# A convolution and normalization kernel: operations moved off VectorE, averages in one f32 matmul, a smaller split of x

## What was changed

The addition of the row sums to the statistics and the low half of the Toeplitz block move from VectorE to GpSimd. The averages go through one f32 matmul of two columns, straight from where the aggregation wrote them, in place of four split columns and their copies; VectorE reads the mean and the variance with single operations. Gain and offset move from GpSimd to VectorE, with one SBUF tensor operand and per-partition scalars, and the shift of the rows to ScalarE. x is split for its first column block alone, so xh and xl have half their size (the second block is multiplied in f32 before and after). The lag of the normalization grows from 9 to 10 steps. Semaphores follow; at the end of the kernel the last rows are shared by VectorE and ScalarE, and the order of the last averages is another (not shown).

```diff
@@ -43,7 +43,7 @@
 LAG_T = 1
 LAG_W, LAG_U, LAG_Z, LAG_RED = 2, 2, 3, 4
 LAG_MEAN = 6
-LAG_SPREAD, LAG_NORM = 7, 9
+LAG_SPREAD, LAG_POWER, LAG_NORM = 7, 9, 10
 
 LAG_LOAD_XT, LAG_LOAD_T, LAG_LOAD_W, LAG_LOAD_X = 1, 3, 3, 5
 LAG_STORE = LOAD_AHEAD + LAG_NORM + 1
...
@@ -157,8 +157,8 @@
 
         xt_sb = sb("xt_sb", [P, XR, IMGS, BLOCKS, SIDE])
         x_sb = sb("x_sb", [P, 4, BLOCKS, PAIR, SIDE])
-        xh = sb("xh", [P, 4, PAIR, BLOCKS, SIDE], F32R)
-        xl = sb("xl", [P, 4, PAIR, BLOCKS, SIDE], F32R)
+        xh = sb("xh", [P, 4, PAIR, SIDE], F32R)
+        xl = sb("xl", [P, 4, PAIR, SIDE], F32R)
         toep_whole = sb("toep_whole", [P, XR, 2, SIDE])
         toep = sb("toep", [P, 2, 2, 2, SIDE], F32R)
         uh = sb("uh", [P, 2, BLOCKS, PAIR, SIDE], F32R)
...
@@ -173,19 +173,15 @@
         products = sb("products", [P, 2, BLOCKS, PAIR, SIDE], mybir.dt.bfloat16)
         red = sb("red", [P, XR, GROUPS])
         stat = sb("stat", [P, XR, GROUPS, 6])
-        mv = sb("mv", [P, XR, 2])
+
+        avg_in = sb("avg_in", [P, XR, 3])
+        neg_mean = sb("neg_mean", [P, XR, 1])
         dev = sb("dev", [P, XR, 1])
-        moment = sb("moment", [P, XR, 1])
-
-
-        to_average = sb("to_average", [P, XR, 4], F32R)
-        averages = sb("averages", [P, XR, 2])
+        spacer = sb("spacer", [P, 1])
         veps = sb("veps", [P, XR, 1])
         rstd = sb("rstd", [P, XR, 1])
         gain = sb("gain", [P, XR, 1])
-        spacer = sb("spacer", [P, 1])
-        centred = sb("centred", [P, XR, GROUPS])
-        shift0 = sb("shift0", [P, XR, GROUPS])
+        offset = sb("offset", [P, XR, 1])
         shift = sb("shift", [P, XR, GROUPS])
 
 
...
             pool.wait_ge(const_ready, 4)
 
+            def shift_means(ms):
+
+                r = ms.ring(XR)
+                wait(pool, red_ready, ms, 2)
+                wait(pool, bn_ready, ms, 2)
+                means = stat[:, r].rearrange("p g (h s) -> p g h s", h=2)[:, :, :, 1]
+                nc.gpsimd.tensor_tensor(means, means, red[:, r].unsqueeze(2).broadcast_to([P, GROUPS, 2]),
+                                        ALU.add).then_inc(shifted, 1)
+
+            def inverse_deviation(vs, reads):
+
+                r = vs.ring(XR)
+                pool.wait_ge(averages_read, reads)
+                nc.gpsimd.tensor_tensor(rstd[:, r], veps[:, r], minus_half[:, :], ALU.pow).then_inc(rstd_ready, 1)
+
             def stage(st):
 
-
-                co = st.trail(LAG_NORM)
-                if starts(co):
-                    r = co.ring(XR)
-                    wait_chan(pool, veps_ready, co, 2)
-                    nc.gpsimd.tensor_tensor(rstd[:, r], veps[:, r], minus_half[:, :], ALU.pow)\
-                        .then_inc(rstd_ready, 1)
-                    wait_chan(pool, rstd_ready, co, 1)
-                    nc.gpsimd.tensor_tensor(gain[:, r], rstd[:, r], chan_value(1, co), ALU.mult)\
-                        .then_inc(gain_ready, 1)
-
-                    wait_chan(pool, averages_ready, co, 1 + ending(co, 4) + ending(co, 2))
-                    nc.gpsimd.tensor_tensor(centred[:, r], red[:, r],
-                                            averages[:, r, 0:1].broadcast_to([P, GROUPS]), ALU.subtract)\
-                        .then_inc(centred_ready, 1)
-                    wait_chan(pool, gain_ready, co, 1)
-                    wait_chan(pool, centred_ready, co, 1)
-                    nc.gpsimd.tensor_tensor(shift0[:, r], centred[:, r],
-                                            gain[:, r].broadcast_to([P, GROUPS]), ALU.mult)\
-                        .then_inc(shift0_ready, 1)
-                    wait_chan(pool, shift0_ready, co, 1)
-                    nc.gpsimd.tensor_tensor(shift[:, r], shift0[:, r],
-                                            chan_value(2, co).broadcast_to([P, GROUPS]), ALU.add)\
-                        .then_inc(shift_ready, 1)
-
+                vs = st.trail(LAG_POWER)
+                if starts(vs) and not ending(vs, 4):
+                    inverse_deviation(vs, vs.channel(2))
+
+                ms = st.trail(LAG_MEAN)
+                if starts(ms):
+                    shift_means(ms)
+
+                ts = st.trail(LAG_T)
+                if starts(ts):
+                    t = ts.ring(2)
+                    wait_chan(pool, th_ready, ts, 1)
+                    nc.gpsimd.tensor_tensor(toep[:, t, :, 1], toep_whole[:, ts.ring(XR)],
+                                            toep[:, t, :, 0].bitcast(F32), ALU.subtract)\
+                        .then_inc(tl_ready, 1)
 
                 if active(st):
                     wait(pool, xh_ready, st, 1)
                     r, h = st.ring(XR), st.half()
-                    nc.gpsimd.tensor_tensor(xl[:, st.slot(4)], xt_sb[:, r, PAIR * h:PAIR * (h + 1)],
+                    nc.gpsimd.tensor_tensor(xl[:, st.slot(4)], xt_sb[:, r, PAIR * h:PAIR * (h + 1), 0],
                                             xh[:, st.slot(4)].bitcast(F32), ALU.subtract)\
                         .then_inc(xl_ready, 1)
 
...
-            run_steps(pool, PAIRS, 2 * UNROLL, LAG_NORM + 1, stage)
+            run_steps(pool, PAIRS, 2 * UNROLL, LAG_MEAN - 3, stage)
+            inverse_deviation(Step(0, PAIRS - 4), CH)
+            shift_means(Step(0, PAIRS - 2))
+            inverse_deviation(Step(0, PAIRS - 2), CH + 2)
 
         @block.scalar
...
                     wait(act, u_done, st, -3)
-                    nc.scalar.activation(xh[:, st.slot(4)], xt_sb[:, r, PAIR * h:PAIR * (h + 1)],
+                    nc.scalar.activation(xh[:, st.slot(4)], xt_sb[:, r, PAIR * h:PAIR * (h + 1), 0],
                                          ACT.Copy).then_inc(xh_ready, 1)
 
                 ts = st.trail(LAG_T)
...
+                    r = no.ring(XR)
+                    wait_chan(act, offset_ready, no, 1)
+                    nc.scalar.activation(shift[:, r], red[:, r], ACT.Identity, bias=offset[:, r],
+                                         scale=gain[:, r]).then_inc(shift_ready, 1)
+                if active(no) and not ending(no, 2):
                     if no.first_of_channel():
                         wait_chan(act, shift_ready, no, 1)
                     r, h = no.ring(XR), no.half()
...
 
-                mm(ps_avg[:, :], ones[:, :], to_average[:, slot], True, True).then_inc(averaged, 1)
+                mm(ps_avg[:, :], ones[:, :].bitcast(F32), avg_in[:, slot, 0:2], True, True)\
+                    .then_inc(averaged, 1)
 
             def stage(st):
 
...
                             o = u_bank(us)[:, h, b, :]
-                            mm(o, xh[:, s, b, 0, rows], toep[:, t, 1, 0, :], True, False)
-                            mm(o, xh[:, s, b, 0, rows], toep[:, t, 1, 1, :], False, False)
-                            mm(o, xl[:, s, b, 0, rows], toep[:, t, 1, 0, :], False, False)
+                            mm(o, xh[:, s, b, rows], toep[:, t, 1, 0, :], True, False)
+                            mm(o, xh[:, s, b, rows], toep[:, t, 1, 1, :], False, False)
+                            mm(o, xl[:, s, b, rows], toep[:, t, 1, 0, :], False, False)
                             last = mm(o[:, P:SIDE], xt_sb[:, r, PAIR * us.half() + b, 1, rows],
                                       toep_whole[:, r, 1, 0:P], False, True)
                     last.then_inc(u_done, 1)
...
                                     par[:, COL_DECAY:COL_DECAY + SIDE].rearrange("p (i n) -> p i n", i=2),
                                     ALU.mult).then_inc(filt_ready, 1)
 
-            def read_averages(slot):
-
-                nc.vector.tensor_reduce(averages[:, slot].unsqueeze(2),
-                                        ps_avg[:, :].rearrange("p (q h) -> p q h", h=2),
-                                        mybir.AxisListType.X, ALU.add).then_inc(averages_ready, 1)
-
-            def add_epsilon(slot):
-
-                nc.vector.tensor_scalar(veps[:, (slot - 1) % XR], averages[:, slot, 1:2], BN_EPS, None,
-                                        ALU.add).then_inc(veps_ready, 1)
+            def read_mean(vs):
+
+                nc.vector.tensor_scalar(neg_mean[:, vs.ring(XR)], ps_avg[:, 1:2], -1.0, None, ALU.mult)\
+                    .then_inc(neg_mean_ready, 1)
+
+            def variance(vs):
+
+                nc.vector.tensor_scalar(veps[:, vs.ring(XR)], ps_avg[:, 0:1], BN_EPS, None, ALU.add)\
+                    .then_inc(averages_read, 1)
 
             def second_moment(vs):
 
                 r, after = vs.ring(XR), (vs.ring(XR) + 1) % XR
-                nc.vector.tensor_scalar(dev[:, r], mv[:, r, 0:1], averages[:, r, 0:1], None,
-                                        ALU.subtract).then_inc(dev_ready, 1)
+                wait_chan(dve, neg_mean_ready, vs, 1)
+                nc.vector.tensor_scalar(dev[:, r], avg_in[:, r, 1:2], neg_mean[:, r], None, ALU.add)\
+                    .then_inc(dev_ready, 1)
                 wait_chan(dve, dev_ready, vs, 1)
```

(171 more changed lines are left out.)

## The program it belongs to

```python
# layer 0: long convolution of every 256 x 256 channel image with an outer product of two filters
k = einsum('ijk,imk->ijmk', hx, hy)          # hx, hy from a small network with sines
x = irfft2(rfft2(x) * rfft2(k))[..., :256, :256] + x * bias[:, None, None]
# layer 1: batch 4, 64 channels, 256 x 256, all f32
scores = einsum('bpsd,bptd->bpst', x, x) / sqrt(256)
y = x + sum(scores * weights[None], axis=-1, keepdims=True)
y_hat = (y - mean(y, (0, 2, 3))) * rsqrt(var(y, (0, 2, 3)) + 1e-5)   # per channel
return y_hat * gamma + beta
```

## Baseline

| what | before |
|---|---|
| time, median of 3 runs | 1053.43 us (1052.99 to 1054.06) |
| span of the profiled execution | 1051.1 us |
| mean granted TensorE clock | 0.994 |
| busy: TensorE / VectorE / ScalarE / GpSimd | 976.6 / 1006.9 / 689.6 / 779.9 us |
| the chain that ended last, by engine | VectorE 79%, issue 14%, TensorE 3% |
| period of one channel (copy of u on ScalarE, 500.03 and 515.91 us) | 15.88 us |
| TensorE waits for ul / for zl, in sum | 33.3 us (62 times) / 14.6 us (69 times) |
| GpSimd xl and zl, one each | 2407 and 2408 ns |
| the low half of the second moment on VectorE, one element | 190 ns |

### Its profile

How to read it: one execution, slowest core, us unless ns; L and a number is a source line. 1 busy time by engine, 2 the same in 40 slices (tenths; PEclk the granted TensorE clock), 3 DMA queues, 4 the chain that set the end, 5 groups by cost and what they waited for, 6 DMA issues and landing times.

```text
span 1051.1 us, 19009 instructions
## 1 busy us (share of the span) xinstructions
PE 976.6 (93%) x5371; PEld 810.1 (77%) x5371; DVE 1006.9 (96%) x2598; ACT 689.6 (66%) x1019; POOL 779.9 (74%) x646
## 2 busy tenths in 40 slices
PE   8999999999999999999999999999999999999994
PEld 6777787787777777777777777777877877877783
DVE  2899999999999999999999999999999999999997
ACT  3456666666666766766766766766766666666664
POOL 3667877877877877877877877777777778778772
PEclk9999999999999999999999999999999999999997
DMA  7647777777787777777776876777777777777644
GB/s 234 226 168 202 259 234 203 252 235 214 243 239 213 246 230 215 251 225 220 256 219 224 247 227 223 243 208 246 237 212 246 238 206 247 235 207 248 198 140 161
DMA packets 73295, 235.90 MB, mean 224 GB/s; under 512 B 7232, under 2 KB 24128, under 8 KB 65088
## 3 DMA queue, kind: packets, MB, share of 16 engines
q1 hardware_dynamic: 73280, 235.73, 72.8%
HBM read 168.40 MB, written 67.31 MB: 224 GB/s over the span
## 4 chain that ended last, share of the span: by engine, by line
DVE 79%; issue 14%; PE 3%; DVEq 1%; POOL 1%; DMA 1%; ACT 1%; POOLq 0%
DVE stat L701 15%; DVE ul L728 14%; DVE products L690 14%; DVE z_sb L668 14%; DVE stat L646 9%; DVE moment L630 3%; DVE mv L653 2%; PE ps_c L468 1%; DVE toep L718 1%; PE ps_u L468 1%; DVE to_average L656 1%; DVE to_average L634 1%; DVE red L690 1%; DVE veps L621 1%; DVE dev L627 1%
## 5 line engine op out<-in xcount | busy, mean ns | idle before, releaser
L392 POOL TENSOR_TENSOR zl<-z_sb,zh 128x1024 fp32r<-128x1024 f32 x126 | 303.4, 2408 | 205.4 <-ACT zh L460 205.4
L451 ACT ACTIVATE out_sb<-z_sb,shift,gain 128x256 f32<-128x256 f32 x496 | 256.9, 590 | 135.5 <-POOL shift L369 135.5
L377 POOL TENSOR_TENSOR xl<-xt_sb,xh 128x1024 fp32r<-128x1024 f32 x128 | 308.0, 2407 | 15.4 <-ACT xh L413 15.4
L468 PE MATMUL ps_u<-toep,xh 128*128 128x256 f32 x1016 | 239.4, 317 | 34.9 <-DVE ul L728 33.3
L468 PE MATMUL ps_z<-uh,toep 128*128 128x512 f32 x768 | 271.2, 407 | 0.1
L460 ACT ACTIVATE zh<-z_sb 128x1024 fp32r<-128x1024 f32 x128 | 134.7, 1052 | 196.6 <-DVE z_sb L668 196.6
L468 PE MATMUL ps_c<-zh,wh 128*128 128x512 f32 x508 | 208.4, 410 | 22.4 <-POOL zl L392 14.6
L468 PE MATMUL ps_c<-zh,wl 128*128 128x512 f32 x508 | 199.0, 392 | 0.0
L468 PE MATMUL ps_c<-zl,wh 128*128 128x512 f32 x508 | 198.7, 391 | 0.0
L468 PEld LDWEIGHTS ps_u<-toep,xh 128*128 128x128 f32 x1016 | 158.1, 191 | 51.9 <-issue 43.7
L468 PE MATMUL ps_u<-toep_whole,xt_sb 128*128 128x128 f32 x1016 | 195.1, 273 | 0.0
(11 more groups left out here) (66 smaller groups left out, 1125.4 us busy)
## 6 DMA issues: line engine op xcount, KB each, us to landing
xt_sb<-xt_in SPq DMA_DIRECT2D x64, 1024.0 KB, 9.1
x_sb<-x_in SPq DMA_DIRECT2D x128, 512.0 KB, 6.2
out<-out_sb SPq DMA_DIRECT2D x124, 512.0 KB, 3.1
w_sb<-wt_in SPq DMA_DIRECT2D x64, 256.0 KB, 6.5
toep_whole<-filters_padded SPq DMA_DIRECT2D x64, 256.0 KB, 7.1
out<-z_sb SPq DMA_DIRECT2D x4, 512.0 KB, 2.7
par<-params_in SPq DMA_DIRECT2D x1, 224.0 KB, 4.5
par<-params_in SPq DMA_DIRECT2D x1, 194.0 KB, 2.4
```

The source lines that it names most:

```text
L377: nc.gpsimd.tensor_tensor(xl[:, st.slot(4)], xt_sb[:, r, PAIR * h:PAIR * (h + 1)], xh[:, st.slot(4)].bitcast(F32), ALU.subtract)\
L392: nc.gpsimd.tensor_tensor(zl[:, zs.slot(2)], z_sb[:, r, h], zh[:, zs.slot(2)].bitcast(F32), ALU.subtract)\
L451: last = nc.scalar.activation(to[:, k, b], z_sb[:, r, h, k, b], ACT.Identity, bias=shift[:, r, g:g + 1], scale=gain[:, r])
L468: return nc.tensor.matmul(o, a, b, start=start, stop=stop)
```

## Forecast, written ahead of the run

The prediction took TensorE to bind at 14.75 us per channel instead of VectorE's 15.88: 1.13 us saved times about 63 channels, 71 us, so 1053.4 - 71 = 982 us, 8 times in 10 between 970 and 1006 us.

## Timing with the edit

Run time went down by 7.9%.

| | before | after |
|---|---|---|
| time, median | 1053.23 us | 970.03 us (968.82 to 970.26) |
| ratio | | 0.9206, 95% interval 0.9193 to 0.9219 |
| span of the profiled execution | 1051.1 us | 966.9 us |
| busy: TensorE / VectorE / ScalarE / GpSimd | 976.6 / 1006.9 / 689.6 / 779.9 us | 944.4 / 749.8 / 681.3 / 671.5 us |
| period of one channel | 15.88 us | 14.45 us |

The kernel became 7.9% faster, 83 us where 71 us were forecast. Its time lies at the lower edge of the range that began at 970 us: the median is 970.03 us, and the ratio puts it at 969.6 us. The gain is in the steady stretch, 88.9 us of the span; the start gives back 1.1 us and the end 3.6 us.

The account below looks back on a forecast made before the run.

Parts of the forecast that it names:

- That VectorE set the pace, and that most of the two long operations was waiting beside GpSimd: Steady stretch: VectorE busy 295.26 of 300 us; the 1627 and 1622 ns operations mostly wait, as a like one took 190 ns.
- That what leaves VectorE's busy time leaves the period: Steady stretch: since VectorE sets the pace, time taken off it shortens the period of 15.88 us per channel.
- That VectorE would fall from 15.6 to 11.3 us per channel and TensorE bind: Steady stretch: VectorE estimated at 11.3 us per channel instead of 15.6, so TensorE sets the pace.
- the three groups' 3.97 us: VectorE, per channel: statistics shift (1627 ns), low half of the mean (1622 ns) and of the Toeplitz block (720 ns) go away.
- TensorE's pace of 14.75 us per channel: Steady stretch: two pairs about 14.4 us, with f32 average and hand-overs 14.75 us; saves 1.13 us per channel.
- The end unchanged: Kernel's end, a serial chain of small operations: left unchanged in the forecast, with no gain or loss counted.
- The strongest way to the other side, VectorE waiting for GpSimd's shifted statistics: Every channel: two waits of one zl split (2.41 us) put VectorE at 16.5 us, kernel at 1092 us; slower given 0.05.
- That the smaller split of x only loosens a chain: GpSimd and ScalarE: halved work on xl and xh only loosens the chain z, zh, zl; no saving counted.

## Afterwards

### Why the gain was forecast, and why its size was off

**The cause.** In the kernel before, VectorE set the pace (295 of 300 us busy), and 3.2 us of its 15.88 us per channel were two tiny operations, one of 16 elements (1627 ns) and one of a single element (1622 ns). Each has two SBUF tensors as inputs and was held until the 2.4 us split that GpSimd was running had ended: with that split halved, and VectorE's instructions left as they were, the one-element operation took 582 ns and the kernel 983.0 us. To free one of them is enough: with the one-element subtraction written as a tensor-scalar operation, a single instruction, nothing else, it took 215 ns and the kernel 963.7 us, 6 us less than the whole change with its 970.0 us. From there TensorE binds, without any idle time, at 14.39 to 14.45 us per channel, and the whole change's further savings on VectorE and GpSimd (80% and 73% busy there, 96% and 85% with the one instruction) bought no more time. The Trainium skill has this rule on the page "SBUF — State Buffer", section "Who interferes with whom": VectorE and GpSimd share a port pair as an exclusive lock, and a VectorE instruction with two SBUF inputs contends with a GpSimd instruction that reads SBUF, the later one being blocked to the other's end. The trace agrees: in 60 of 64 channels the one-element operation ends within 0.05 us of the GpSimd split beside it, while the subtraction of ul, with one input in PSUM and one in SBUF, takes 1.21 to 1.23 us in every neighbourhood in the kernel before; where a pair that the rule names ran without a hold (0.16 us beside the power operation, last section), the measurement decides.

**That VectorE set the pace, and that most of the two long operations was waiting beside GpSimd: right.** The same addition takes 232 ns on GpSimd in the changed kernel, and the same subtraction 215 ns in the form with a per-partition scalar.

**That what leaves VectorE's busy time leaves the period: wrong as a rule.** With the 16-element addition alone moved to GpSimd, VectorE was busy 95.7 us less and the kernel took 10 us more. In the whole change the step did no harm, as TensorE, and not VectorE, sets the forecast period.

**That VectorE would fall from 15.6 to 11.3 us per channel and TensorE bind: right, with VectorE 0.3 us too low.** VectorE measured 11.6 us per channel (240.35 of 300 us, 14.45 us per channel), which is 15.6 us less the three groups' 3.97 us and nothing more, and TensorE is busy for 300.00 of 300 us.

**TensorE's pace of 14.75 us per channel: the mis-sized term.** It measured 14.45 us: two steps of 7.19 and 7.12 us, 0.13 us for the f32 average, and nothing for hand-overs. The prediction put 14.4 us for the two steps and some 0.35 us for the average and the hand-overs, so most of the excess is in that allowance, for which its rows had no more than the old average's 0.17 us. Its 14.4 us are close to the measured 14.31 us by luck: the step that it read, 7.57 us less the printed wait of 0.20 us for zl, gives 14.74 us for two. That step was disturbed by more than the printed wait. TensorE in the kernel before, around the wait, which ends with the first c product at 508.88 us:

```profile
508.07 0.39 PE L468 MATMUL ps_z<-ul,toep 128*128 128x512 f32 x1
508.30 0.39 PE L468 MATMUL ps_z<-uh,toep 128*128 128x512 f32 x1
...
509.19 0.40 PE L468 MATMUL ps_c<-zl,wh 128*128 128x512 f32 x1
509.42 0.39 PE L468 MATMUL ps_c<-zh,wl 128*128 128x512 f32 x1
```

The last z product and the first c product start 0.58 us apart where neighbours stand 0.23 us apart, so 0.35 us was lost there, and the first matmul after the wait took 0.08 us more than its pitch. Without both the step is 7.14 us, as in the changed kernel. 0.30 us times 63 channels is 19 us of gain that the sum left out.

**The end unchanged: wrong, by 3.6 us.** From the last copy of u to the end it took 28.5 us before and takes 32.1 us. ScalarE rounds the last z only behind a block of normalization that had to wait for its offset, so the last zl comes late and TensorE stands idle. The end of the changed kernel, TensorE and VectorE:

```profile
947.33 1.23 DVE L689 TENSOR_TENSOR zl<-z_sb,zh 128x1024 fp32r<-128x1024 f32 x1 [1.97 <-ACT zh L467]
...
948.70 0.77 PE L483 MATMUL ps_u<-zh,wh 128*128 128x512 f32 x1 [3.26 <-DVE zl L689]
949.27 0.63 PE L483 MATMUL ps_u<-zl,wh 128*128 128x512 f32 x1
949.69 0.63 PE L483 MATMUL ps_u<-zh,wl 128*128 128x512 f32 x1
...
951.99 0.40 PE L483 MATMUL ps_u<-zh,wl 128*128 128x512 f32 x1
952.22 0.40 PE L483 MATMUL ps_u<-zh,wh 128*128 128x512 f32 x1
```

With only the one instruction changed, the last c product starts 11.4 us after the last copy of u and takes 2.85 us to its average; in the whole change it starts 13.9 us after it and takes 4.21 us. Behind the last copy of u lie 3.5 of the 4.9 us between the two profiled spans, and so most of the 6 us by which the single instruction beats the whole change; that another order at the end would win it back was not tried. In sum the steady stretch gained 88.9 us where 71 us were forecast, and the start and the end gave back 4.7 us, which the sum did not have: 970 us in place of 982 us, at the lower edge of the range.

**The strongest way to the other side, VectorE waiting for GpSimd's shifted statistics: real, but not in this kernel.** With that one move alone it did happen: VectorE idled 1.76 us per channel for the addition behind zl, and the kernel took 1063.4 us, 1% more than before. The forecast for this case, 1092 us, had VectorE at 16.5 us per channel, which is 11.7 us and two waits for zl, not the prediction's own 11.3 us. In the changed kernel VectorE has 2.9 us per channel to spare, and no wait for the statistics shows in its profile.

**That the smaller split of x only loosens a chain: right here, wrong for the kernel before.** In the changed kernel the whole split put back costs nothing (969.5 us). In the kernel before, the smaller split alone took the time to 983.0 us, since xl's length was the length of the hold (582 ns in place of 1622).

### What to carry to other kernels

A tiny VectorE operation with a mean far above that of its like (1622 ns on one element, where another took 190 ns) is to be looked up in the timeline beside GpSimd's: if both end together, it is held, and another form with one SBUF tensor and a per-partition scalar can free it without moving any work. To move such an operation to the engine that holds it may only turn a held instruction into an idle wait, and a shorter operation on an engine that isn't the bottleneck can pay through the hold. For the pace of the engine that binds next, take the start-to-start distance of an undisturbed stretch, not a disturbed one less its printed idle time, and give an allowance only where a row shows it.

### What the runs showed of the hardware

The hold goes both ways, and isn't met by every pair. In the kernel before, GpSimd's one-column gain product took 0.39 us where it began beside VectorE's Toeplitz split, ending with it, and 0.19 us at the end of the kernel. In the changed kernel the 16-element addition on GpSimd, 0.22 us otherwise, took 1.13 us beside a zl split on VectorE (from 940.97 to 942.19 us), and ended at 942.26 us. In the kernel before, VectorE's low half of the second moment, with two SBUF inputs too, ran in 0.16 us beside GpSimd's power operation of 0.55 us without being held, in 61 of 64 channels.

TensorE's granted clock was 1.00 before the idle 3.26 us at the end of the changed kernel, and 0.50 (1.2 GHz) from 948.7 to 951.0 us behind it: the matmuls started 0.43 us apart in place of 0.23 us. In the kernel with the one instruction changed, the same product came after an idle time of 0.89 us and kept the clock of 1.00.
